# Five edge loops written out with constant waits, and the attention loops' target one-hots moved from GpSimd to VectorE

## The chip, the cores and the metric

The kernel runs on one core of a Trainium2 chip. The metric is the device time of one execution, in microseconds. Engines are named as in the profile: PE is TensorE's matmul, PEld its weight load, DVE is VectorE, ACT is ScalarE, POOL is GpSimd, SP is SyncE, which here only issues DMAs.

## The reference

A graph of 3125 nodes (64 scalars and 32 vectors each) and 50,000 edges, sorted by target node, goes through four equivariant message-passing layers, all in float32.

- Layers 0 and 3 are attention layers. Per edge, the source's and the target's transformed features are added, multiplied by edge weights (from 16 or 64 edge attributes) in a tensor product with the edge's direction, put through dense layers to get one logit per head (4 or 8 heads) and values, and a softmax over the edges of each target weights the values before they are summed per target.
- Layers 1 and 2 are convolution layers: edge weights from a two-layer MLP, a tensor product with gathered features, a plain sum per node.
- Between them are per-node normalizations and linear layers. Layer 3's edge weights also need two layer-normalized hidden layers per edge ("radial" below), which are computed in a loop of their own.

## The kernel before

Edges are placed, in a first phase, into groups of 256 slots (two rows, u = 0 and 1, on 128 partitions) such that a group holds edges of one block of 125 nodes alone. There are NG = 220 groups. Five loops run over the groups, in this order: the attention loop of layer 0, the loops of layers 1 and 2 (`late_edges`), the radial loop (`radial_hidden`), and the attention loop of layer 3. Between them stand per-node phases, which have no such loop and which the change leaves alone.

In each loop every engine has its own program, a list of stages with lags: in body i an engine does, in a fixed order, stage A for group i, stage B for group i - 2, and so on. What one engine needs of another it waits for on a counting semaphore. `steps` (L106) runs the bodies: the first few are written out, the middle ones stand in a hardware loop (`Fori`) whose body holds 4 groups (RING) or, in the attention loops, 6 (DEEP), and the last ones are written out again. In the hardware loop group numbers are registers, so each wait's target is worked out in registers; a `sem_inc` on a semaphore that nobody reads (`gate`, `pe_gate`, `dve_gate`, `sp_gate`) gives such a wait an instruction to sit on. In layer 0's attention loop a `part` is interleaved in the first 25 iterations (150 groups): SP loads and POOL scatters the edges' source-ordered copies that layer 1 will read (L1344, eight scatters per three groups).

The attention loop (`attention_edges`) in POOL's body i, in order:

- `gather` (L1304): two indirect DMAs that fetch the sources' features of group i; it waits for the group's rows (`row_in`) and for the buffer (`tensored`).
- `one_hot` (L1328): two `tensor_scalar` compares that make the one-hot matrix of the targets of group i, 128 x 125 for each u; it waits for `row_in` and for `summed`, the PE total that last read this buffer (group i - 6).
- `add_target` (L1315): two indirect DMAs that add the targets' features onto the gathered ones of group i - 1.
- `split` (L1288 to L1295): four small operations that cut the logits of group i - 3 into three bfloat16 parts, after DVE has made them (`logited`).

DVE's body i has `tensor` (group i - 2, its first instruction is L1714 in layer 0 and L1724 in layer 3; it waits for `whole`, the landing of `add_target`, and for `weighed`, the PE edge weights), `locate`, `argue`, `add`, `logits` (i - 3), `weight`, `maxima` (i - 4, L1794), and in layer 0 `second_product` (i - 3). `argue` and `maxima` contain the reads of a block number into a register (`value_load`) that stay as they are.

PE's body has `front` (i - 1), which transposes the one-hots and waits for `hots`; `turn_first` (L1394), the maxima's spreads (L1485), `edge_weights` (L1387), `dense`, `fetch` (L1498), `turn_logits` (L1434, waits for `parted`, the end of `split`) and last `total` (L1510, i - 5), whose end is `summed`. In layer 0 the second product's transposes and the value matmuls come in between.

What sets the order of the work is this order of stages on each engine, and the buffers: six per attention group (two in some places), four rows in the other loops.

Of the kernel before, what the change touches and what calls it, by code (L numbers as in the profile page):

```python
# [9 lines left out]
ALU = mybir.AluOpType  # L10
# [9 lines left out]
PB, NB = 125, 25  # L20
EP, EC = 125, 400
GE = 256
NG = E // GE + NB
# [74 lines left out]
def group(j, c, lag, ring=RING, count=NG):  # L98


    g = ring * j + (c - lag)
    if isinstance(g, int) and not 0 <= g < count:
        return None
    return g, (c - lag) % ring, j + (c - lag) // ring


def past(g, n):

    return g >= n if isinstance(g, int) else True
# [319 lines left out]
class NodeLinear:  # L429

    def __init__(self, k, width, fill, fills, slices, evacs, products, outs):
        self.k, self.fill, self.fills, self.slices = k, fill, fills, slices
        self.evacs, self.products, self.outs = evacs, products, outs
        self.staged, self.turned, self.copied, self.multiplied, self.stored, self.gate = (
            k.sem(n) for n in ("staged", "turned", "copied", "multiplied", "stored", "gate"))
# [23 lines left out]
    def pe(self, pe):  # L459
        evacs, outs = len(self.evacs), len(self.outs)  # L460

        def body(j, c):
            g = group(j, c, 0, 2, NB)
            if g:
                b, s, _ = g
                pe.wait_ge(self.staged, self.fills * b + self.fills)
                if past(b, 2):
                    pe.wait_ge(self.copied, evacs * b - evacs)
                pe.sem_inc(self.gate, 1)
                for n, (lo, hi) in enumerate(self.slices):  # L470
                    last = pe.transpose(self.pt[s][0:hi - lo, n, 0:PB], self.stage[s][:, lo:hi],
                                        self.k.const("ident", PB)[:, 0:PB])
                last.then_inc(self.turned, 1)
            g = group(j, c, 1, 2, NB)
            if g:
# [4 lines left out]
                pe.sem_inc(self.gate, 1)  # L480
# [215 lines left out]
def late_edges(k, tag, rows_dram, width, block_of, gather_col, local_col, y_cols, silu, acc):  # L696
# [6 lines left out]
    with k.phase(tag), nc.Block() as block:  # L703
# [13 lines left out]
        (cleared, hots, turned, copied, hidden, silued, weighed, multiplied, summed, added, gate,  # L717
         compared, tanhed, sp_gate) = (
            k.sem(n) for n in ("cleared", "hots", "turned", "copied", "hidden", "silued", "weighed",
                               "multiplied", "summed", "added", "gate", "compared", "tanhed",  # L720
                               "sp_gate"))
        view = rows_dram.rearrange("(g p u) w -> g p u w", p=128, u=2)

        @block.sync
        def _(sp):
            def body(j, c):
                g, s, r = group(j, c, 0)
                if past(g, RING):
                    sp.wait_ge(hots, g - RING + 1)
                    sp.wait_ge(turned, g - RING + 1)  # L730
                    sp.sem_inc(sp_gate, 1)
                    sp.wait_ge(gathered[s], r * 32)
                sp.sem_inc(sp_gate, 1)
                sp.dma_start(rows[s][:], view[ds(g, 1)].rearrange("a p u w -> p (a u) w"))\
                    .then_inc(row_in[s], 16)
            steps(sp, body, 0)

        @block.gpsimd
        def _(pool):
            def body(j, c):  # L740
                at = group(j, c, 0)
                if at:
# [4 lines left out]
                    pool.sem_inc(gate, 1)  # L747
# [7 lines left out]
                if at:  # L755
# [4 lines left out]
                    pool.sem_inc(gate, 1)  # L760
# [44 lines left out]
        def _(pe):  # L805
            fc1, fc2 = (k.wt(f"{tag[0:2]}_fc{n}") for n in (1, 2))

            def body(j, c):
                at = group(j, c, 0)
                if at:  # L810
# [4 lines left out]
                    pe.sem_inc(gate, 1)  # L815
# [5 lines left out]
                if at:  # L821
# [6 lines left out]
                    pe.sem_inc(gate, 1)  # L828
# [14 lines left out]
                if at:  # L843
                    g, s, r = at
                    pe.wait_ge(copied, g + 1)
                    pe.sem_inc(gate, 1)
# [3 lines left out]
                if at:  # L850
# [4 lines left out]
                    pe.sem_inc(gate, 1)  # L855
# [76 lines left out]
def radial_hidden(k, tag):  # L932
# [3 lines left out]
    with k.phase(tag), nc.Block() as block:  # L936
# [14 lines left out]
        turned, copied, ones, gate, sp_gate = (  # L951
            k.sem(n) for n in ("turned", "copied", "ones", "gate", "sp_gate"))
# [9 lines left out]
        def _(sp):  # L962
            def body(j, c):
                at = group(j, c, 0)
                if at:
                    g, s, r = at
                    if past(g, RING):
                        sp.wait_ge(turned, g - RING + 1)
                        sp.sem_inc(sp_gate, 1)
# [3 lines left out]
                if at:  # L973
                    g, s, r = at
                    sp.wait_ge(silued[1], g + 1)
                    sp.sem_inc(sp_gate, 1)
# [19 lines left out]
        def _(pe):  # L996
            pe.wait_ge(ones, 3 + 2 + RING)

            def turn(at):
# [4 lines left out]
                pe.sem_inc(gate, 1)  # L1004
# [5 lines left out]
            def multiply(n, at):  # L1010
# [9 lines left out]
                pe.sem_inc(gate, 1)  # L1020
# [6 lines left out]
            def flip(n, at):  # L1027
# [4 lines left out]
                pe.sem_inc(gate, 1)  # L1032
# [120 lines left out]
def later(g, n):  # L1153

    return min(g + n, NG) if isinstance(g, int) else g + n


def attention_edges(k, tag, heads, keys, head_w, acc):
# [10 lines left out]
    with k.phase(tag), nc.Block() as block:  # L1169
# [49 lines left out]
         weighted, summed, added, gate, rowed, log_turned, dve_gate, pe_gate,  # L1219
         sp_gate, parted, prepared, padding) = (  # L1220
# [4 lines left out]
                "added", "gate", "rowed", "log_turned", "dve_gate", "pe_gate",  # L1225
                "sp_gate", "parted", "prepared", "padding"))
# [20 lines left out]
        def _(sp):  # L1247
            def body(j, c):
# [5 lines left out]
                sp.sem_inc(sp_gate, 1)  # L1254
                sp.dma_start(rows[s][:], view[ds(g, 1)].rearrange("a p u w -> p (a u) w"))\
                    .then_inc(row_in[s], 16)
                if not first:
                    if past(g, DEEP):
                        sp.wait_ge(weighed, g - DEEP + 1)
                    sp.sem_inc(sp_gate, 1)  # L1260
# [3 lines left out]
            def source_rows(j, c):  # L1264
# [6 lines left out]
                sp.sem_inc(sp_gate, 1)  # L1271
# [7 lines left out]
        def _(pool):  # L1279
            def split(at):  # L1280
# [6 lines left out]
                pool.sem_inc(gate, 1)  # L1287
# [4 lines left out]
                pool.sem_inc(gate, 1)  # L1292
# [4 lines left out]
            def gather(at):  # L1297
# [4 lines left out]
                pool.sem_inc(gate, 1)  # L1302
# [7 lines left out]
            def add_target(at):  # L1310
                g, s, r = at
                pool.wait_ge(gathered[s], r * 32 + 32)
                pool.sem_inc(gate, 1)
# [7 lines left out]
            def one_hot(at):  # L1321
                g, s, r = at
                pool.wait_ge(row_in[s], r * 16 + 16)
                if past(g, DEEP):
                    pool.wait_ge(summed, g - DEEP + 1)
                pool.sem_inc(gate, 1)
# [11 lines left out]
            def place_sources(j, c):  # L1338
                n = c // 3
                if c % 3 == 0:  # L1340
                    pool.wait_ge(src_in[n], j * 48 + 48)
                    pool.sem_inc(gate, 1)
# [11 lines left out]
        def _(pe):  # L1354
# [3 lines left out]
            def front(at):  # L1358
# [5 lines left out]
                pe.sem_inc(pe_gate, 1)  # L1364
# [9 lines left out]
            def edge_weights(at):  # L1374
# [8 lines left out]
                pe.sem_inc(pe_gate, 1)  # L1383
# [14 lines left out]
            def turn_first(at):  # L1398
# [7 lines left out]
                pe.sem_inc(pe_gate, 1)  # L1406
                turn(ten[0], turned1)

            def dense(at):
# [6 lines left out]
                pe.sem_inc(pe_gate, 1)  # L1416
# [9 lines left out]
            def turn_logits(at):  # L1426
# [5 lines left out]
                pe.sem_inc(pe_gate, 1)  # L1432
# [5 lines left out]
            def turn_second(at):  # L1438
                g, s, r = at
                if first:  # L1440
# [3 lines left out]
                    pe.sem_inc(pe_gate, 1)  # L1444
                    turn(ten[1], turned2)

            def values(at):

                g, s, r = at
                if first:  # L1450
# [3 lines left out]
                    pe.sem_inc(pe_gate, 1)  # L1454
# [10 lines left out]
            def maxima(at):  # L1465
# [5 lines left out]
                pe.sem_inc(pe_gate, 1)  # L1471
                spread_pairs(0, 2)

            def more_maxima(at):

                g, s, r = at
                if not first:
                    pe.wait_ge(evac1, later(g, 3))
                    pe.sem_inc(pe_gate, 1)
# [10 lines left out]
            def fetch(at):  # L1490
# [4 lines left out]
                pe.sem_inc(pe_gate, 1)  # L1495
# [7 lines left out]
            def total(at):  # L1503
# [4 lines left out]
                pe.sem_inc(pe_gate, 1)  # L1508
# [107 lines left out]
        def _(dve):  # L1616
# [42 lines left out]

            def product(a, b, cvec, dvec, xvec, y0, y, m, sem, base):  # L1660
# [121 lines left out]
            def maxima(at):  # L1782
# [6 lines left out]
                for n in range(heads):  # L1789
                    if n % 2 == 0:  # L1790
                        dve.wait_ge(spread, g * PAIRS + n // 2 + 1)
                        dve.sem_inc(dve_gate, 1)
# [853 lines left out]
```

## Time and profile before

| | us |
|---|---|
| median of 3 runs (9680.76 to 9693.28) | 9690.01 |
| profiled execution, its own time | 9676.98 |
| its span | 9675.1 |

| engine | busy us | share of the span |
|---|---|---|
| PE | 7379.3 | 76% |
| PEld | 6269.9 | 65% |
| DVE | 6534.4 | 68% |
| POOL | 6196.3 | 64% |
| ACT | 3532.0 | 37% |

The shares are means over phases with different limits, so the profile is read loop by loop. The loops take, from the first to the last group's mark on DVE: layer 0's attention 2904.4 us (797.8 to 3702.2), layer 1's 949.3, layer 2's 948.2, the radial loop 724.2, layer 3's attention 2542.3; all else together is some 1600 us. "Idle before" an instruction is time in which its engine ran nothing; "issue" as its cause means that no semaphore event in the profile explains it: the engine's sequencer was busy or waiting with something that the profile does not count as work (register arithmetic, branches, code that is being fetched, waits that are put on such instructions).

### The profile page before, as it was taken

The numbers are of one execution on the slowest core, as the hardware profiler recorded it, in microseconds if no ns is written. First come the engines' busy times: TensorE is split into PE (matmuls) and PEld (weight loads), VectorE is DVE, ScalarE is ACT, GpSimd is POOL, SyncE is SP. The second block draws the span as 40 slices with busy tenths as digits, with TensorE's granted clock in tenths as the row PEclk, the third lists the DMA queues.
The fourth block names the chain that finished last, engine by engine and source line by source line (L and its number), as shares of the span: only waits on it lengthen the run. The fifth ranks groups of instructions, "written<-read, shape, count | busy, mean of one in ns | idle before, by whom it ended". The sixth has DMA issues, their size and how long they took to land. (4 is left out here: it accounts for less than half of the span.)

```text
span 9675.1 us, 192193 instructions
## 1 busy us (share of the span) xinstructions
PE 7379.3 (76%) x41668; PEld 6269.9 (65%) x41668; DVE 6534.4 (68%) x25462; ACT 3532.0 (37%) x10585; POOL 6196.3 (64%) x7538
## 2 busy tenths in 40 slices
PE   0305787777888888999989997788777777777776
PEld 0204677767777776777767776677666666666665
DVE  4405777777788886555566665566777777777773
ACT  0002233232333332555556664688322222222222
POOL 6877888888876662777647773344566666666650
PEclk9999888888889996999989997555677777777775
DMA  5332222222221121222212221111222222222220
GB/s 199 79 61 46 45 45 45 45 45 45 45 41 34 35 34 23 53 54 54 49 43 59 59 59 27 48 48 48 47 43 41 43 42 43 42 42 43 42 36 9
DMA packets 684781, 468.52 MB, mean 48 GB/s; under 512 B 312707, under 2 KB 641592, under 8 KB 684003
## 3 DMA queue, kind: packets, MB, share of 16 engines
q0 software_dynamic: 256000, 249.17, 14.5%
q1 hardware_dynamic: 418178, 188.98, 8.2%
q10 hardware_dynamic: 10078, 25.68, 0.7%
q14 instruction: 478, 3.92, 0.1%
q8 instruction: 47, 0.77, 0.0%
HBM read 364.19 MB, written 97.24 MB: 48 GB/s over the span
## 5 line engine op out<-in xcount | busy, mean ns | idle before, releaser
L1315 POOL DMA_INDIRECT l_edges_message<-target_table,l_edges_rows x880 | 1422.3, 1616 | 207.5 <-issue 202.2
L839 PE MATMUL l_edges_sums<-l_edges_prod,l_edges_hot 128*125 128x192 f32 (+1 forms) x7040 | 1173.3, 320 | 8.2 <-issue 7.7
L1304 POOL DMA_INDIRECT l_edges_message<-message_table,l_edges_rows x880 | 900.9, 1024 | 399.6 <-issue 366.9
L1585 ACT ACTIVATE l_edges_logits_turned<-l_edges_head_logits 12x256 bf16<-12x256 f32 (+1 forms) x440 | 163.9, 373 | 2604.8 <-PE l_edges_head_logits L1434 2604.8
L839 PEld LDWEIGHTS l_edges_sums<-l_edges_prod,l_edges_hot 128*125 128x125 f32 x7040 | 1088.4, 188 | 10.3 <-issue 10.3
L1394 PE MATMUL l_edges_turned<-k_consts,l_edges_tensor_product 128*128 128x128 f32 x5280 | 797.1, 301 | 376.7 <-DVE l_edges_tensor_product L1688 190.0
L749 POOL DMA_INDIRECT l_edges_message<-message_table,l_edges_rows x880 | 871.6, 990 | 257.3 <-issue 209.5
L1328 POOL TENSOR_SCALAR l_edges_hot<-k_consts,l_edges_rows 128x125 f32<-128x125 f32 x880 | 613.3, 704 | 658.8 <-issue 652.2
L1420 PE MATMUL l_edges_dense<-l_edges_dense_v,l_edges_tensor_turned 128*128 128x128 f32 x5280 | 976.0, 335 | 0.0
L1394 PEld LDWEIGHTS l_edges_turned<-k_consts,l_edges_tensor_product 128*128 128x128 f32 x5280 | 668.1, 155 | 448.7 <-issue 447.0
L1420 PEld LDWEIGHTS l_edges_dense<-l_edges_dense_v,l_edges_tensor_turned 128*128 128x128 f32 x5280 | 908.7, 246 | 72.3 <-issue 61.7
L799 ACT ACTIVATE l_edges_hot<-l_edges_hot,l_edges_rows 128x125 f32<-128x125 f32 x3080 | 936.5, 390 | 5.0 <-POOL l_edges_hot L762 5.0
L1555 ACT ACTIVATE l_edges_tensor_turned<-l_edges_turned 128x1024 f32<-128x1024 f32 x660 | 671.8, 1018 | 372.7 <-PE l_edges_turned L1394 370.2
L1387 PE MATMUL l_edges_weights<-k_weights,l_edges_features 16*128 16x224 f32 (+1 forms) x1760 | 549.2, 442 | 307.3 <-DVE l_edges_group_max L1794 295.7
L762 POOL TENSOR_SCALAR l_edges_hot<-k_consts,l_edges_rows 128x125 f32<-128x125 f32 x880 | 527.3, 606 | 326.5 <-PE l_edges_sums L839 217.8
L1344 POOL DMA_INDIRECT rows_by_src<-l_edges_src_rows,l_edges_src_index x400 | 519.3, 1298 | 174.9 <-issue 145.4
L1387 PEld LDWEIGHTS l_edges_weights<-k_weights,l_edges_features 16*128 16x128 f32 (+1 forms) x1760 | 354.4, 223 | 404.8 <-issue 376.8
L646 POOL DMA_INDIRECT rows_by_dst<-place_row_buffer,front_dst_slot x400 | 490.6, 1226 | 168.2 <-issue 121.4
L992 POOL TENSOR_TENSOR l_radial_variance<-l_radial_variance,k_minus_half 128x2 f32<-128x2 f32 x440 | 298.2, 695 | 454.2 <-DVE l_radial_variance L1118 454.2
L1794 DVE CUSTOM_DVE_ANT_0 l_edges_junk<-l_edges_weights,l_edges_off_block 125x256 f32<-125x256 f32 x880 | 338.6, 422 | 247.9 <-issue 128.6
L1460 PE MATMUL l_edges_values<-l_edges_vlin_v,l_edges_tensor_turned 128*128 128x128 f32 x2640 | 485.9, 335 | 0.0
L1460 PEld LDWEIGHTS l_edges_values<-l_edges_vlin_v,l_edges_tensor_turned 128*128 128x128 f32 x2640 | 474.2, 255 | 0.0
(370 smaller groups left out, 18141.6 us busy)
## 6 DMA issues: line engine op xcount, KB each, us to landing
l_edges_rows<-rows_by_dst SPq DMA_DIRECT2D x660, 90.0 KB
l_edges_message<-message_table,l_edges_rows POOLq DMA_INDIRECT x1760
rows_by_dst<-front_pad_d SPq DMA_DIRECT2D x20, 990.0 KB, 17.3
l_radial_rows<-rows_by_dst SPq DMA_DIRECT2D x220, 90.0 KB
place_row_buffer<-in_edge_rows_dram SPq DMA_DIRECT2D x50, 328.1 KB
rows_by_src<-front_pad_s ACTq DMA_DIRECT2D x20, 759.0 KB
l_edges_rows<-rows_by_src SPq DMA_DIRECT2D x220, 69.0 KB
l_edges_message<-target_table,l_edges_rows POOLq DMA_INDIRECT x880, 3.5
```

What stands on the lines that cost most here:

```text
L749: pool.indirect_dma_start(out=msg[s][:, u, :], out_offset=None, in_=k.table, in_offset=bass.IndirectOffsetOnAxis(ap=rows[s][:, u, gather_c ...
L762: last = pool.tensor_scalar(hot[s % 2][:, u, 0, :], k.const("nodes"), rows[s][:, u, local_col:local_col + 1], None, ALU.is_equal)
L799: last = act.activation(hot[s % 2][:, u, y + 4 - n_y, :], one_hot, ACT.Identity, scale=rows[s][:, u, lo_y + y:lo_y + y + 1])
L839: last = pe.matmul(out[0:PB, bank, col:col + n], hot[b][:, u, y, :], m, start=u == 0, stop=u == 1, skip_group_check=True)
L1304: pool.indirect_dma_start(out=msg[s][:, u, :], out_offset=None, in_=k.table, in_offset=bass.IndirectOffsetOnAxis(ap=rows[s][:, u, R_SRC:R_ ...
L1315: pool.indirect_dma_start(out=msg[s][:, u, :], out_offset=None, in_=k.table_dst, in_offset=bass.IndirectOffsetOnAxis(ap=rows[s][:, u, R_DS ...
L1328: last = pool.tensor_scalar(hot[s][:, u, :], k.const("nodes"), rows[s][:, u, R_LDST:R_LDST + 1], None, ALU.is_equal)
L1387: last = pe.matmul(p_w[:, u, 0:WN], feat[s][0:kd, u * 128:u * 128 + 128], wr, start=True, stop=True)
L1394: last = pe.transpose(p_t[:, u, t * 128:t * 128 + 128], src[:, u, t * 128:t * 128 + 128], k.const("ident"))
L1420: pe.matmul(p_d[:, u * DW + 128:u * DW + 256], ten_t[0][:, u, 1 + i, :], dense_v[:, i, :], start=i == 0, stop=i == 2, skip_group_check=True)
L1460: last = pe.matmul(out[:, :, sh - vh:head_w], ten_t[1][:, u, 1 + i, :], vlin_v[:, i, :, :, :].rearrange("p h x q -> p h (x q)"), start=Fal ...
L1555: act.activation(dst[:].rearrange("p u t e -> p u (t e)"), p_t[:], ACT.Copy)\
```

## The change

`steps` writes all bodies out. The `gate` increments, which carried register waits, go. In the attention loops `one_hot` leaves POOL's body, where it stood between `gather` and `add_target`, and becomes the last stage of DVE's body, one `tensor_tensor` compare for both u (250 columns) in place of two `tensor_scalar` compares of 125.

```diff
 def steps(eng, body, lag, ring=RING, count=NG, part=None, until=0):
-    first = -(-(lag + ring) // ring)
-    for j in range(first):
-        for c in range(ring):
-            body(j, c)
-            if part:
-                part(j, c)
-    if part:
-        with eng.Fori(first, until) as j:
-            for c in range(ring):
-                body(j, c)
-                part(j, c)
-        first = until
-    with eng.Fori(first, count // ring) as j:
-        for c in range(ring):
-            body(j, c)
-    for i in range(count - count % ring, count + lag):
+    for i in range(count + lag):
         body(i // ring, i % ring)
+        if part and i // ring < until:
+            part(i // ring, i % ring)
...
@@ attention_edges, pool
-            def one_hot(at):
-                g, s, r = at
-                pool.wait_ge(row_in[s], r * 16 + 16)
-                if past(g, DEEP):
-                    pool.wait_ge(summed, g - DEEP + 1)
-                pool.sem_inc(gate, 1)
-                for u in range(2):
-                    last = pool.tensor_scalar(hot[s][:, u, :], k.const("nodes"),
-                                              rows[s][:, u, R_LDST:R_LDST + 1], None, ALU.is_equal)
-                last.then_inc(hots, 1)
-                for stage, lag in ((gather, 0), (one_hot, 0), (add_target, 1), (split, 3)):
+                for stage, lag in ((gather, 0), (add_target, 1), (split, 3)):
...
@@ attention_edges, vector
+            def one_hot(at):
+                g, s, r = at
+                dve.wait_ge(row_in[s], r * 16 + 16)
+                if past(g, DEEP):
+                    dve.wait_ge(summed, g - DEEP + 1)
+                dve.tensor_tensor(hot[s][:], k.const("nodes").unsqueeze(1).to_broadcast([128, 2, PB]),
+                                  rows[s][:, :, R_LDST:R_LDST + 1].to_broadcast([128, 2, PB]),
+                                  ALU.is_equal).then_inc(hots, 1)
-                                   (maxima, 4), (second_product, 3)):
+                                   (maxima, 4), (second_product, 3), (one_hot, 0)):
```

## Rows read from the trace of the kernel before

**Rows 1.** Windows of the loops: bounds, length, busy time per engine, granted clock, DMA.
```profile
797.80:2846.50 2048.70, 1625.18 (x10400) 1444.33 (x10401) 1583.83 (x6251) 616.85 (x1638) 1651.99 (x1894) 0.88 0.26 45
2846.50:3702.20 855.70, 709.68 (x4840) 628.88 (x4839) 734.12 (x2899) 284.88 (x759) 535.21 (x685) 0.91 0.21 34
3875.30:4824.60 949.30, 948.97 (x5230) 753.99 (x5228) 532.18 (x1527) 517.98 (x1740) 687.16 (x866) 1.00 0.24 53
4962.00:5910.20 948.20, 947.72 (x5224) 752.82 (x5222) 602.68 (x1743) 643.41 (x2172) 686.20 (x865) 1.00 0.25 58
6126.50:6850.70 724.20, 642.60 (x3043) 564.97 (x3042) 494.04 (x2187) 592.83 (x1525) 296.17 (x437) 0.50 0.19 47
6873.00:9415.30 2542.30, 1891.20 (x10448) 1648.30 (x10449) 1997.93 (x8918) 618.09 (x1742) 1632.85 (x2180) 0.79 0.23 42
```
**Rows 2.** Windows of L1714 alone, layer 0: length, busy (count of bodies), clock, DMA.
```profile
956.30:2846.30 1890.00, 58.41 (x138) 0.87 0.26 45
2846.30:3597.30 751.00, 25.03 (x60) 0.91 0.20 34
```
**Rows 3.** POOL's groups by line, 956.7 to 2770: count | busy, mean ns | idle before.
```profile
L1344 POOL DMA_INDIRECT rows_by_src<-l_edges_src_rows,l_edges_src_index x355 | 462.0, 1301 | 156.0 <-issue 129.5 <-DVE l_edges_tensor_product L1672 9.1 <-DVE l_edges_prod L1717 7.3
L1315 POOL DMA_INDIRECT l_edges_message<-target_table,l_edges_rows x264 | 435.1, 1648 | 62.7 <-issue 61.9 <-DVE l_edges_logits L1768 0.8
L1328 POOL TENSOR_SCALAR l_edges_hot<-k_consts,l_edges_rows 128x125 f32<-128x125 f32 x264 | 161.6, 626 | 4.8
```
**Rows 4.** Waits of DVE, 956.7 to 2846.5: us, times, longest.
```profile
DVE l_edges_prod L1714 <- DMA l_edges_message<-target_table,l_edges_rows: 154.5, 82, 3.7
```
**Rows 5.** Timeline of DVE, layer 0: a body after the loop's branch, start us, us.
```profile
1507.02 0.42 DVE L1714 TENSOR_TENSOR l_edges_prod<-l_edges_weights,l_edges_message 128x256 f32<-128x256 f32 x1 [3.15 <-issue]
...
1508.69 0.35 DVE L1675 TENSOR_TENSOR l_edges_dot_terms<-l_edges_prod,l_edges_rows 128x192 f32<-128x192 f32 x1
1508.95 0.75 DVE L1677 TENSOR_TENSOR l_edges_cross_terms<-l_edges_prod,l_edges_rows 128x576 f32<-128x576 f32 x1
1509.62 0.55 DVE L1680 TENSOR_TENSOR l_edges_tensor_product<-l_edges_prod,l_edges_rows 128x384 f32<-128x384 f32 x1
```
**Rows 6.** Timeline of DVE, layer 0's written-out end: two bodies' first instructions.
```profile
3679.57 0.42 DVE L1714 TENSOR_TENSOR l_edges_prod<-l_edges_weights,l_edges_message 128x256 f32<-128x256 f32 x1
...
3690.91 0.41 DVE L1714 TENSOR_TENSOR l_edges_prod<-l_edges_weights,l_edges_message 128x256 f32<-128x256 f32 x1
```
**Rows 7.** Windows of L1724 alone, layer 3's hardware loop.
```profile
7000.50:9382.50 2382.00, 59.48 (x204) 0.79 0.23 42
```
**Rows 8.** Waits of DVE, 7000.9 to 9382.8.
```profile
DVE l_edges_tensor_product L1724 <- issue: 103.1, 33, 3.3
DVE l_edges_exp_arg L1814 <- ACT l_edges_logits_turned L1585: 81.8, 92, 1.5
DVE l_edges_tensor_product L1724 <- DMA l_edges_message<-target_table,l_edges_rows: 74.5, 100, 1.8
```
**Rows 9.** Timeline of layer 3, four links of one chain in one body.
```profile
7026.17 0.83 PE L1510 MATMUL l_edges_values<-l_edges_exp,l_edges_hot 128*125 128x168 f32 x4
...
7027.21 1.34 POOL L1328 TENSOR_SCALAR l_edges_hot<-k_consts,l_edges_rows 128x125 f32<-128x125 f32 x2 [1.46 <-issue]
...
7030.63 1.57 POOL L1315 DMA_INDIRECT l_edges_message<-target_table,l_edges_rows  x1 [0.31 <-issue]
...
7034.63 0.29 DVE L1724 TENSOR_TENSOR l_edges_tensor_product<-l_edges_weights,l_edges_message 128x128 f32<-128x128 f32 x1 [0.36 <-DMA l_edges_message<-target_table,l_edges_rows]
```
**Rows 10.** Timeline of DVE, layer 3's written-out start: two bodies' first instructions.
```profile
6945.36 0.29 DVE L1724 TENSOR_TENSOR l_edges_tensor_product<-l_edges_weights,l_edges_message 128x128 f32<-128x128 f32 x1 [1.60 <-DMA l_edges_message<-target_table,l_edges_rows]
...
6955.63 0.29 DVE L1724 TENSOR_TENSOR l_edges_tensor_product<-l_edges_weights,l_edges_message 128x128 f32<-128x128 f32 x1
```
**Rows 11.** Waits in the radial loop, 6150 to 6830.
```profile
POOL l_radial_variance L992 <- DVE l_radial_variance L1118: 400.1, 206, 2.0
DVE l_radial_centred L1123 <- POOL l_radial_variance L992: 214.4, 412, 0.7
```

More of the change, by code:

```diff
@@ L101, in group @@
     g = ring * j + (c - lag)
-    if isinstance(g, int) and not 0 <= g < count:
+    if not 0 <= g < count:
         return None
@@ L107, in past @@
 def past(g, n):
-    return g >= n if isinstance(g, int) else True
+    return g >= n
 def steps(eng, body, lag, ring=RING, count=NG, part=None, until=0):
-    first = -(-(lag + ring) // ring)
-    for j in range(first):
-        for c in range(ring):
-            body(j, c)
-            if part:
-                part(j, c)
-    if part:
-        with eng.Fori(first, until) as j:
-            for c in range(ring):
-                body(j, c)
-                part(j, c)
-        first = until
-    with eng.Fori(first, count // ring) as j:
-        for c in range(ring):
-            body(j, c)
-    for i in range(count - count % ring, count + lag):
+    for i in range(count + lag):
         body(i // ring, i % ring)
+        if part and i // ring < until:
+            part(i // ring, i % ring)
 class Kernel:
@@ L433, in __init__ @@
         self.evacs, self.products, self.outs = evacs, products, outs
-        self.staged, self.turned, self.copied, self.multiplied, self.stored, self.gate = (
-            k.sem(n) for n in ("staged", "turned", "copied", "multiplied", "stored", "gate"))
+        self.staged, self.turned, self.copied, self.multiplied, self.stored = (
+            k.sem(n) for n in ("staged", "turned", "copied", "multiplied", "stored"))
         self.stage = [k.sb(f"stage{c}", [PB, width]) for c in range(2)]
@@ L716, in late_edges @@
         gathered = [k.sem(f"gathered{s}") for s in range(RING)]
-        (cleared, hots, turned, copied, hidden, silued, weighed, multiplied, summed, added, gate,
-         compared, tanhed, sp_gate) = (
+        (cleared, hots, turned, copied, hidden, silued, weighed, multiplied, summed, added,
+         compared, tanhed) = (
             k.sem(n) for n in ("cleared", "hots", "turned", "copied", "hidden", "silued", "weighed",
-                               "multiplied", "summed", "added", "gate", "compared", "tanhed",
-                               "sp_gate"))
+                               "multiplied", "summed", "added", "compared", "tanhed"))
         view = rows_dram.rearrange("(g p u) w -> g p u w", p=128, u=2)
@@ L950, in radial_hidden @@
         out_done = [k.sem(f"out_done{s}") for s in range(RING)]
-        turned, copied, ones, gate, sp_gate = (
-            k.sem(n) for n in ("turned", "copied", "ones", "gate", "sp_gate"))
+        turned, copied, ones = (
+            k.sem(n) for n in ("turned", "copied", "ones"))
         mul, cent, squared, vard, powed, normed, flipped, affined, silued = (
@@ L1003, in turn @@
                     pe.wait_ge(copied, g)
-                pe.sem_inc(gate, 1)
                 for u in range(2):
@@ L1019, in multiply @@
                     pe.wait_ge(cent[n], g - 1)
-                pe.sem_inc(gate, 1)
                 for u in range(2):
@@ L1031, in flip @@
                     pe.wait_ge(affined[n], 2 * g)
-                pe.sem_inc(gate, 1)
                 for u in range(2):
@@ L1153, in later @@
 def later(g, n):
-    return min(g + n, NG) if isinstance(g, int) else g + n
+    return min(g + n, NG)
 def attention_edges(k, tag, heads, keys, head_w, acc):
@@ L1218, in attention_edges @@
          squashed, logited, turned2, evac2, valued, spread, maxed, renewed, fetched, argued, exped,
-         weighted, summed, added, gate, rowed, log_turned, dve_gate, pe_gate,
-         sp_gate, parted, prepared, padding) = (
+         weighted, summed, added, rowed, log_turned, parted, prepared, padding) = (
             k.sem(n) for n in (
@@ L1224, in attention_edges @@
                 "spread", "maxed", "renewed", "fetched", "argued", "exped", "weighted", "summed",
-                "added", "gate", "rowed", "log_turned", "dve_gate", "pe_gate",
-                "sp_gate", "parted", "prepared", "padding"))
+                "added", "rowed", "log_turned", "parted", "prepared", "padding"))
         view = k.by_dst.rearrange("(g p u) w -> g p u w", p=128, u=2)
@@ L1363, in front @@
                     pe.wait_ge(copied, NF * g)
-                pe.sem_inc(pe_gate, 1)
                 if first:
@@ L1507, in total @@
                     pe.wait_ge(added, g * 2)
-                pe.sem_inc(pe_gate, 1)
                 for u in range(2):
```

30 lines of the change are left out of this document (removed).

## The prediction

> **What bounds the kernel now.** I read the table of windows first, one window per loop [rows 1]. The loops of layers 1 and 2 have PE busy for 948.97 of 949.30 us and 947.72 of 948.20 at full granted clock: nothing but PE counts there. The radial loop has no full engine: PE 89% at the lower clock, DVE 68%, POOL 41%. Its waits [rows 11] show POOL waiting 400 us for DVE and DVE 214 us for POOL, with no branch or register work among them: a two-engine cycle in which each waits for the other's arithmetic. The two attention loops are where no engine is full and the change acts, so I split each by what limits it.
>
> Layer 0's loop has two paces [rows 2]: 1890.0 / 138 = 13.70 us a group while the source copies are placed (the first 150 groups), 751.0 / 60 = 12.52 after. In the first part the groups of POOL [rows 3] say why. Over 132 groups the scatters cost (462.0 + 156.0) / 132 = 4.68 us a group with the idle time before them, the target gathers 3.77, the one-hots (161.6 + 4.8) / 132 = 1.26; the idle time is of a kind that precedes every indirect DMA, and POOL's stages follow each other with no wait for another engine worth the name. POOL is the limit, and the wait list of DVE agrees: 154.5 us for the landing of the target gather [rows 4]. In the second part POOL has room (535 of 856 us) and DVE is the limit: busy 734 of 856 [rows 1], and most of the rest is the gap at the loop's branch, 3.15 us once in six groups [rows 5]. Where the same bodies are already written out, two of them stand 3690.91 - 3679.57 = 11.34 us apart [rows 6].
>
> Layer 3's loop takes 2382.0 / 204 = 11.68 us a group [rows 7]. Its DVE waits [rows 8], per group: 0.51 at the branch, 0.40 for ACT's copy of the logits, 0.37 for the target gather. The last is a chain [rows 9]: PE's total ends at 7027.00, POOL, idle for 1.46 us, starts the one-hots at 7027.21, then come the target gathers, of which the second starts at 7030.63, and DVE's next body can start at 7034.63, after 0.36 us of waiting for that landing. POOL's one-hots wait for a buffer that `total` frees, and the gathers queue behind them. A written-out body without such a wait at its end took 6955.63 - 6945.36 = 10.27 us [rows 10]; 11.68 less the three waits is 10.40, about the same.
>
> **The change part by part.** The sum goes against the profiled execution's own 9676.98 us, which is 13 below the median.
>
> *One-hots off POOL, placing part.* Per group POOL loses 1.26 us. The first target gather then follows a DMA and not a compare, and gets the 0.31 us gap that the second has now [rows 9], where the mean of both is 62.7 / 264 = 0.24 [rows 3], so 0.17 before the first: +0.14. Net 1.12, pace 12.58. DVE's pace with its new stage (next part) is 11.7 to 11.9, so POOL stays the limit. 150 x 1.12 = -168 us. Bounds: 0 if POOL's pace is not made of its own instructions, and 150 x (13.70 - 11.66) = -306 if DVE alone were left.
>
> *The one-hot on DVE.* The trace has no such compare; the nearest are elementwise operations of two SBUF inputs. From start to start 192 columns take 8.95 - 8.69 = 0.26 us, 576 take 0.67 [rows 5]; 250 lie at 0.26 + 58 x 1.07 ns = 0.32 us. It ends DVE's body. Its waits are old: `row_in` was asked for three bodies earlier, and `summed` of group i - 6 is what `add` waited for in the same body, so nothing stands behind it. PE's `front` wants it one body later, in layer 0 after a set of transposes, in layer 3 while PE is still on the last body's total. Where DVE is the limit it costs 0.32 a group, at least 0 (a body that ends in a wait), and I take all of it.
>
> *Layer 0, after the placing.* The branch gap and the register work go: 11.34 [rows 6], + 0.32 = 11.66. I add 0.2 for bodies in which PE is late; 11.86 against 12.52, over the 64 groups that are in the loop: -42. Bounds: -13 (only 3.15 / 6 = 0.53 goes, 0.32 comes) and -76 (the compare hidden). In the placing part the gap is already covered by POOL.
>
> *Layer 3.* The branch wait (0.51) goes, and the wait for the target gather (0.37) with its cause: POOL's gathers no longer queue behind `summed`. What is late next is PE's chain to ACT's logits (0.40); I leave half of it. 10.27 + 0.32 + 0.20 = 10.79 against 11.68, over 204 groups: -182. Bounds: -39 (only the branch goes and the compare comes: 0.51 - 0.32 = 0.19) and -288 (10.27, compare hidden).
>
> *Gates, register work and branches elsewhere.* In layers 1 and 2 PE's sequencer runs ahead of a full array, so 0; the cover would be gone only if PE had gaps, of which there are 0.8 us in 1897. Radial: 0, the cycle's links are arithmetic. Bound for both: a branch of the short bodies costs at most a few tenths of a us once in four groups, all hidden.
>
> The Trainium skill (Runtime: NRT & Kernel Launch, section Instruction fetch mechanics) says that a taken branch whose target is outside the fetched window stalls for a fetch, and that straight code is fetched ahead, mostly hidden. The 3.15 us at the branch fits, and the written-out bodies show no such gap; were its "mostly hidden" false for 220 groups in a row, the last rival below would hold.
>
> The Trainium skill (GPSIMD Engine Reference, section Specifications) says that POOL's SBUF interface is shared with VectorE and is contended by instructions with two SBUF inputs, which the new compare is. No run here shows it by itself. If it held POOL for the whole 0.32 us in each placing group, the sum would be 48 us worse, 9333.
>
> **Sum.** 9677 - 168 - 42 - 182 = 9285; on the medians' scale 9298. I give 9290.
>
> **The rivals.**
>
> *Layer 3 keeps its waits* (9457). PE's granted clock there is 0.79 [rows 1], a mixture of both levels, and PE's lateness takes the place of the branch: only the lower bounds hold outside the placing, 9677 - 168 - 13 - 39. For it: DVE already waits for ACT in 92 of 204 bodies [rows 8]. Against: the branch gap idles PE too, and the one-hot takes up part of such waits.
>
> *POOL does not speed up* (9453). If a queue behind the indirect DMAs sets the placing's pace, the 1.26 us turns into idle time: 9677 - 42 - 182. For: 156 us of unexplained idle time before the scatters [rows 3]. Against: after the placing POOL does the rest of its body with room to spare.
>
> *The compare is hidden everywhere* (9145): the far bounds, 9677 - 168 - 76 - 288. For: body ends with waits. Against: the 11.34 us body has none.
>
> *Straight code is not fetched in time* (9820, slower). Place: every engine. Price: DVE's gap is 3.15 us for a body of 2899 / 70 x 6 = 248 DVE instructions [rows 1, 5]; if each 248 instructions of straight code cost that, PE in layers 1 and 2 has 20,904 of them, 84 x 3.15 = 265 us, all on the path; DVE keeps its gaps in layer 3 (103) and after the placing (35); PE's 30,576 in these two stretches make 388 us, of which I count a third, 129. 9285 + 532 = 9817. It decides for slower when a stretch costs over 392 / 532 x 3.15 = 2.3 us. For: no loop so far has run more than some ten bodies straight. Against: the written-out bodies at both ends [rows 6, 10] have no such gap.
>
> **How the numbers follow.** Forecast 60%; layer 3 keeps its waits 18%; POOL not faster 8%; compare hidden 9%; straight code slow 4%; the rest, no change by cancellation, 1%. A measurement of this kernel tells some 0.2% (19 us) from no change. All but the last two are faster: 0.94 faster, 0.02 within 0.2%, 0.04 slower. The forecast's own range is 9210 to 9390 (its three terms half as sure as their bounds); with the two rivals near 9455 the range is 9190 to 9465, which leaves out the two extremes and little of the forecast.
>
> **What would show it.** Right: L1714 at about 12.6 us a group in the placing part with POOL's row full, 11.9 after it, L1724 at 10.8 in layer 3, no 3-us gap before either; no wait of DVE for the target gather in layer 3; layers 1 and 2 and the radial loop within 5 us of before; a compare of about 0.4 us on DVE whose next instruction starts 0.32 us after it. Wrong: 13.7 a group in the placing with idle POOL; L1724 at 11.3 or more; gaps "issue" of microseconds at regular counts of instructions on PE or ACT; `front` on PE waiting for `l_edges_hot`.

## The result, and the profile after

The changed kernel takes 9078.41 us (median of 4 runs, 9073.24 to 9087.16) against 9691.65 for the kernel before, a ratio of 0.937 (95% interval 0.935 to 0.939). The forecast was 9290 with a range from 9190 to 9465. The sign and the places of the gain were right, its size was not: 613 us for 392, and the time lies below the range.

The windows of the loops after, in the order and with the columns of [rows 1]; each covers the same groups.

```profile
794.80:2610.10 1815.30, 1536.04 (x10409) 1362.12 (x10410) 1614.42 (x6400) 617.48 (x1638) 1492.31 (x1595) 0.92 0.29 51
2610.10:3408.50 798.40, 693.58 (x4829) 613.91 (x4828) 739.81 (x2967) 285.26 (x759) 427.99 (x548) 0.94 0.23 37
3581.60:4530.90 949.30, 946.97 (x5218) 752.22 (x5216) 531.87 (x1525) 516.96 (x1733) 685.19 (x864) 1.00 0.24 54
4668.30:5616.50 948.20, 945.36 (x5212) 751.25 (x5211) 601.16 (x1741) 643.24 (x2168) 684.35 (x862) 1.00 0.26 59
5832.80:6557.00 724.20, 639.20 (x3034) 572.30 (x3033) 491.93 (x2180) 592.28 (x1521) 295.37 (x437) 0.50 0.20 47
6576.30:8816.00 2239.70, 1758.37 (x10453) 1531.21 (x10454) 2027.78 (x9136) 605.66 (x1742) 1403.89 (x1744) 0.83 0.27 48
```

Set beside [rows 1]: the placing part went from 2048.7 to 1815.3 us (-233, forecast -168), the rest of layer 0 from 855.7 to 798.4 (-57, forecast -42), layer 3 from 2542.3 to 2239.7 (-303, forecast -182). The span fell by 602.3; the 9 that are left lie in everything else. For layers 1 and 2 and the radial loop I took windows of the old length: PE still fills the first two, and the radial loop has the same counts to within some ten instructions and still the lower clock throughout. Their lengths show better from the first to the last start of one line: 956.0 us before and 955.5 after for layer 1 (PE's L839, after the change L817), 955.8 and 955.8 for layer 2, 727.5 and 730.1 for the radial loop (VectorE's L1118 and L1089).

The first instruction of VectorE's body in layer 0, for the placing and after it (length, busy time with the count of bodies, granted clock, DMA), the answer to [rows 2]; then in layer 3, to [rows 7].

```profile
937.50:2610.10 1672.60, 57.87 (x138) 0.92 0.29 51
2610.10:3305.00 694.90, 24.64 (x60) 0.94 0.22 38
```
```profile
6696.40:8785.40 2089.00, 57.72 (x204) 0.83 0.27 48
```

That is 1672.6 / 138 = 12.12 us a group (before 13.70, forecast 12.58), 694.9 / 60 = 11.58 (12.52; 11.86) and 2089.0 / 204 = 10.24 (11.68; 10.79). Between experiments I compare paces over the same 136, 60 and 204 bodies of each kernel; over them the kernel before has 13.71, 12.44 and 11.68, the changed one 12.13, 11.58 and 10.24.

GpSimd's lines in 136 groups of the placing part, the answer to [rows 3], and VectorE's wait for the target gather there (us, times, longest), to [rows 4]:

```profile
L1294 POOL DMA_INDIRECT rows_by_src<-l_edges_src_rows,l_edges_src_index x364 | 477.6, 1312 | 95.6 <-issue 81.2 <-DVE l_edges_prod L1665 8.8 <-DVE l_edges_tensor_product L1620 2.4
L1277 POOL DMA_INDIRECT l_edges_message<-target_table,l_edges_rows x272 | 433.1, 1592 | 82.9 <-issue 82.9
```
```profile
DVE l_edges_prod L1662 <- DMA l_edges_message<-target_table,l_edges_rows: 52.7, 80, 1.6
```

The compares are gone from the list, the target gathers cost (433.1 + 82.9) / 136 = 3.79 us a group for 3.77, and the idle time ahead of the scatters fell from 156.0 / 132 = 1.18 to 95.6 / 136 = 0.70.

VectorE's waits in layer 3, the first lines of the list that answers to [rows 8]:

```profile
DVE l_edges_exp_arg L1761 <- issue: 37.1, 168, 0.6
DVE l_edges_exp_arg L1761 <- ACT l_edges_logits_turned L1524: 32.2, 36, 1.3
DVE l_edges_junk L1741 <- issue: 20.4, 132, 0.2
```

Branch and target gather have left it, as forecast. The end of a body there, with the new compare:

```profile
7197.98 0.17 DVE L1755 TENSOR_SCALAR l_edges_running_max<-l_edges_new_max 125x8 f32 x1
7198.06 0.42 DVE L1604 TENSOR_TENSOR l_edges_hot<-k_consts,l_edges_rows 128x250 f32<-128x250 f32 x1
7198.40 0.28 DVE L1672 TENSOR_TENSOR l_edges_tensor_product<-l_edges_weights,l_edges_message 128x128 f32<-128x128 f32 x1
```

It is busy for 0.42 us, and the next body starts 0.34 later: the size forecast (0.4 and 0.32).

### The profile page after: what moved, and what is told of

The parts are those of the page before. It is cut to its first block and busy times, and to the rows that moved or that the text cites. A ratio compares the mean times of both kernels' runs of the same rounds, so it can differ in the third digit from the quotient of the medians.

```text
span 9072.8 us, 155495 instructions
## 1 busy us (share of the span) xinstructions
PE 7137.0 (79%) x41668; PEld 6060.5 (67%) x41668; DVE 6597.4 (73%) x25901; ACT 3523.9 (39%) x10585; POOL 5692.5 (63%) x6658
## 5 line engine op out<-in xcount | busy, mean ns | idle before, releaser
L1277 POOL DMA_INDIRECT l_edges_message<-target_table,l_edges_rows x880 | 1519.1, 1726 | 267.9 <-issue 267.6
L817 PE MATMUL l_edges_sums<-l_edges_prod,l_edges_hot 128*125 128x192 f32 (+1 forms) x7040 | 1172.9, 320 | 8.0 <-DVE l_edges_prod L876 7.8
L817 PEld LDWEIGHTS l_edges_sums<-l_edges_prod,l_edges_hot 128*125 128x125 f32 x7040 | 1088.0, 188 | 10.2 <-issue 9.6
L1342 PE MATMUL l_edges_turned<-k_consts,l_edges_tensor_product 128*128 128x128 f32 x5280 | 729.9, 284 | 249.7 <-ACT l_edges_tensor_turned L1494 182.5
L1366 PE MATMUL l_edges_dense<-l_edges_dense_v,l_edges_tensor_turned 128*128 128x128 f32 x5280 | 909.7, 318 | 0.0
L1366 PEld LDWEIGHTS l_edges_dense<-l_edges_dense_v,l_edges_tensor_turned 128*128 128x128 f32 x5280 | 827.7, 227 | 64.8 <-issue 61.7
L1342 PEld LDWEIGHTS l_edges_turned<-k_consts,l_edges_tensor_product 128*128 128x128 f32 x5280 | 614.2, 145 | 305.4 <-issue 229.6
L742 POOL TENSOR_SCALAR l_edges_hot<-k_consts,l_edges_rows 128x125 f32<-128x125 f32 x880 | 527.3, 606 | 330.9 <-PE l_edges_sums L817 330.4
L1335 PE MATMUL l_edges_weights<-k_weights,l_edges_features 16*128 16x224 f32 (+1 forms) x1760 | 483.8, 398 | 262.0 <-DVE l_edges_group_max L1741 253.0
L1253 POOL CAST l_edges_logit_parts<-l_edges_logits 128x8 bf16<-128x8 f32 (+1 forms) x440 | 192.8, 438 | 758.5 <-DVE l_edges_logits L1716 758.5
L757 ACT ACTIVATE l_edges_features<-l_edges_turned 64x256 f32<-64x256 f32 x440 | 166.1, 378 | 790.2 <-PE l_edges_turned L796 790.2
L833 PE MATMUL l_edges_weights<-k_weights,l_edges_hidden 64*128 64x224 f32 x1760 | 452.5, 376 | 13.5 <-DVE l_edges_hidden L850 13.5
```

The source lines that it names most:

```text
L742: last = pool.tensor_scalar(hot[s % 2][:, u, 0, :], k.const("nodes"), rows[s][:, u, local_col:local_col + 1], None, ALU.is_equal)
L817: last = pe.matmul(out[0:PB, bank, col:col + n], hot[b][:, u, y, :], m, start=u == 0, stop=u == 1, skip_group_check=True)
L1277: pool.indirect_dma_start(out=msg[s][:, u, :], out_offset=None, in_=k.table_dst, in_offset=bass.IndirectOffsetOnAxis(ap=rows[s][:, u, R_DS ...
L1335: last = pe.matmul(p_w[:, u, 0:WN], feat[s][0:kd, u * 128:u * 128 + 128], wr, start=True, stop=True)
L1342: last = pe.transpose(p_t[:, u, t * 128:t * 128 + 128], src[:, u, t * 128:t * 128 + 128], k.const("ident"))
L1366: pe.matmul(p_d[:, u * DW + 128:u * DW + 256], ten_t[0][:, u, 1 + i, :], dense_v[:, i, :], start=i == 0, stop=i == 2, skip_group_check=True)
```

## The experiments

Paces are given as placing / rest of layer 0 / layer 3, in us a group. Beside these runs the kernel before took 9676 to 9684 us, and ratios are to that. The edits are shown shortened.

**Each half alone: straight_pool_hot and loops_dve_hot.**

```
  straight_pool_hot, against the changed kernel:
-   VectorE: (second_product, 3), (one_hot, 0)
+   GpSimd:  (gather, 0), (one_hot, 0), (add_target, 1), (split, 3)
  loops_dve_hot, against the kernel before:
-   GpSimd:  (gather, 0), (one_hot, 0), (add_target, 1), (split, 3)
+   VectorE: (second_product, 3), (one_hot, 0)
```

> The loops written out, without gates, as in the changed kernel, but the one-hots stay on GpSimd. Theory 1 (the straight code and the gates that go with the loops carry more than half of the gain; the one-hot's move carries only GpSimd's 1.14 us a group while the sources are placed and the wait for the target gather in layer 3): placing about 13.2 us a group, layer 0 after it about 11.4, layer 3 about 10.8; in all 9078 + 150 x 1.14 - 70 x 0.16 + 204 x 0.54 = about 9350 us. Rival (the one-hot's move carries nearly all; straight code gives back only the branch gap, 0.51 us x 204 + 0.53 x 64 = 138): about 9550 us, layer 3 at 11.2.

Measured: 9364.93 us, 0.967 (0.966 to 0.969); 13.14 / 11.47 / 10.87.

> The kernel before, loops and gates kept, with only the one-hots moved to VectorE. Theory 1: placing 13.70 - 1.14 = 12.56 us a group, layer 0 after it 12.5 + 0.16 = 12.65, layer 3 11.68 - 0.37 + 0.16 = 11.47; in all 9692 - 171 + 10 - 43 = about 9490 us. Rival (the move carries nearly all of the gain): 9692 - (613 - 138) = about 9215 us, layer 3 near 10.7.

Measured: 9473.34 us, 0.978 (0.977 to 0.980); 12.76 / 12.67 / 11.37.

Both came out by theory 1. The straight code alone gives 319 us, the move alone 210, both together 605 (9683.65 - 9078.41): 76 more than the sum. Most of that is layer 3, where the paces fall by 0.80, 0.31 and 1.44: 0.33 x 204 = 67 us. With straight code alone VectorE's wait for the target gather there, 74.5 us in [rows 8], grows:

```profile
DVE l_edges_tensor_product L1673 <- DMA l_edges_message<-target_table,l_edges_rows: 135.7, 136, 2.3
```

Part of what the branch gave back (61 of 103 us) went into the wait that the move takes away. After the placing the move alone costs: 12.67 for 12.44.

**The order or the engine: pool_hot_last.**

```
- ((gather, 0), (one_hot, 0), (add_target, 1), (split, 3))
+ ((gather, 0), (add_target, 1), (split, 3), (one_hot, 0))
```

> The run straight_pool_hot (loops written out, one-hots on GpSimd) with the one-hot moved to the end of GpSimd's body, behind the target gathers and the split. Theory 1 (what the move to VectorE gave in layer 3 is the order on GpSimd: the target gathers no longer queue behind a compare that waits for PE's total): layer 3 at 10.0 to 10.3 us a group and no wait of VectorE for the target gather, the placing part still at 13.1; in all about 9365 - 0.7 x 204 = 9220 to 9250 us. Rival (it is the engine: the compares' time on GpSimd, and what they take from VectorE): layer 3 stays at 10.8 to 10.9, about 9365 us.

Measured: 9204.18 us, 0.951 (0.949 to 0.952); 13.15 / 11.30 / 10.24. The window of the first instruction of layer 3's 204 bodies (its edges take in one more):

```profile
6824.50:8913.20 2088.70, 59.65 (x205) 0.83 0.27 48
```

VectorE's wait for the target gather is gone with the compare still on GpSimd. The total lies some 16 us under theory 1's, partly because the rest of layer 0 gained too (11.47 to 11.30). In layer 3 what counted was that the gathers no longer stand behind a compare that waits for PE, the chain of [rows 9]. And VectorE's whole compare more or less changes nothing there: 10.24 in both. After the placing it does: 11.58 - 11.30 = 0.28 us.

**The price of a compare: dve_hot_twice.**

```
+ dve.tensor_tensor(twin, nodes, rows_ldst, is_equal)
  dve.tensor_tensor(hot[s], nodes, rows_ldst, is_equal)
```

> The changed kernel with VectorE's compare done twice a group, the first time into a tile that nobody reads. Theory 1 (the compare costs only 0.12 to 0.2 us a group, because at the body's end it takes the place of about 0.2 us in which VectorE waited anyway; a second one finds nothing to fill and costs its whole 0.33 us from start to start): layer 3 10.57 us a group, layer 0 after the placing 11.91, the placing part 0 to 0.15 more; in all 9078 + 0.33 x 274 = about 9168, up to 9190 us. Rival (a compare costs 0.12 wherever it stands, because PE's pace decides): about 9110 us.

Measured: 9167.18 us, 0.948 (0.946 to 0.949); 12.11 / 11.91 / 10.59. A second compare costs 0.33 after the placing and 0.35 in layer 3, nothing in the placing part. The total is theory 1's, but its ground is half wrong: after the placing the first compare costs 0.28, close to its length; in layer 3 it costs nothing.

**The gates: dve_gate and pool_gate.**

```
  dve_gate:
  dve.wait_ge(spread, g * PAIRS + n // 2 + 1)
+ dve.sem_inc(dve_gate, 1)
  pool_gate:
  pool.wait_ge(src_in[n], j * 48 + 48)
+ pool.sem_inc(gate, 1)        # and in gather, add_target, twice in split
```

> The changed kernel with one thing put back: the semaphore increment on VectorE ahead of the maxima (twice a body in layer 0, four times in layer 3). Theory 1 (this gate made the idle time of 0.43 to 0.59 us before the first of the maxima, of which 0.15 to 0.24 is left after the change): layer 3 slower by 0.28 to 0.39 us a group (57 to 80 us), layer 0 after the placing by 0.35 x 64 = 22 us, the placing part by 0 to 40 us, since VectorE has 0.38 us a group of waiting there; in all 9160 to 9220 us. Rival (the idle time went because the one-hot and with it the mask come earlier, or because the register work is gone): 9070 to 9090 us.

Measured: 9102.24 us, 0.940 (0.938 to 0.942); 12.22 / 11.81 / 10.24. A miss: the gate costs 0.23 after the placing, 0.09 in it, nothing in layer 3.

> The changed kernel with the five semaphore increments of GpSimd's body put back (gather, target gather, two in the split, one in the placing). Theory 1 (these made the 0.35 us a group that went between the last operation of the split and the first scatter): placing part slower by up to 0.35 x 150 = 52 us and the split's own steps as before, nothing after it, where GpSimd has room; 9110 to 9135 us. Rival (that time was register work and the loop's own, not the gates): 9070 to 9090 us.

Measured: 9120.96 us, 0.942 (0.940 to 0.943); 12.45 / 11.60 / 10.24. As theory 1 had it: 0.32 us a group, in the placing part alone (0.02 after it), 43 us in all. The idle time ahead of the scatters is back by 134.9 / 136 - 0.70 = 0.29:

```profile
L1299 POOL DMA_INDIRECT rows_by_src<-l_edges_src_rows,l_edges_src_index x363 | 475.2, 1309 | 134.9 <-issue 93.7 <-DVE l_edges_prod L1670 16.5 <-DVE l_edges_tensor_product L1625 10.0
```

**What limits each stretch now: placing_spread, loads_in_maxima, and both.**

```
  placing_spread:
- for col in ((0, 1, 2), (3, 4, 5), (6, 7))[c % 3]:   # 150 bodies
+ for col in (2 * (i % 4), 2 * (i % 4) + 1):          # 200 bodies
  loads_in_maxima:
- blk = value_load(block_of_dst[g])       # ahead of the maxima; locate ahead of argue
+ if n == 1: blk = value_load(block_of_dst[g])
+ if n == 2 and g >= 1: locate((g - 1,))
```

> The changed kernel with the 400 scatters of the source copies issued two a group over 200 groups, not sixteen every six groups over 150. Theory 1 (GpSimd's own instructions set the placing part's pace, VectorE's set the rest): GpSimd has 12.1 - 0.67 x 1.62 = 11.0 us a group, under VectorE's 11.58, so layer 0 runs at 11.6 to 11.7 throughout; 220 x 11.65 = 2563 against 2614, in all about 9028 us. Rival (the scatters slow the loop wherever they run, by what they share with the gathers): 9070 to 9090 us.

Measured: 8989.35 us, 0.929 (0.927 to 0.931); 11.58 / 11.59 / 10.24. With the scatters thinned out GpSimd is no longer the limit, and layer 0 runs at VectorE's pace throughout, as theory 1 had it; the total is 39 us better than it said.

> The changed kernel with VectorE's two loads of a block number into a register moved: both are issued among the maxima instead of ahead of the first of them and ahead of the logits. Theory 1 (the idle time left before these two, 0.17 to 0.24 and 0.23 to 0.34 us a group, is VectorE's own instruction stream: a register load of 0.3 us and what hangs on it, with only some 0.3 us of work queued over it): layer 3 faster by 0.3 to 0.5 us a group, layer 0 after the placing by 0.3 to 0.4, the placing part by at most 0.1; in all 9078 - 0.35 x 274 = about 8980 us. Rival (the two wait for ACT's copy of the logits and for PE's spread matrices, not for the load): 9060 to 9090 us.

Measured: 9043.98 us, 0.935 (0.933 to 0.936); 12.10 / 11.13 / 10.24. Right for layer 0, where 0.45 us a group of VectorE's time was a register load with nothing queued over it, and wrong for layer 3, which does not move.

> The changed kernel with both edits of loads_in_maxima and placing_spread. Theory 1 (in layer 0 VectorE sets the pace once the scatters are spread, and the loads were 0.45 us a group of its idle time): layer 0 at 11.13 to 11.25 us a group throughout, layer 3 unchanged at 10.24; 8989 - 0.4 x 220 = about 8900 us. Rival (GpSimd, with two scatters more or fewer a group, is the limit again just under 11.58): 8960 to 8990 us.

Measured: 8888.70 us, 0.919 (0.917 to 0.921); 11.08 / 11.10 / 10.24, theory 1 in all of it.

**Why layer 3 always takes 10.24: three fillers.**

```
  pe_filler (order of TensorE's stages in layer 3):
- (more_maxima, 4), (edge_weights, 1)
+ (more_maxima, 4), (keep_busy, 2), (edge_weights, 1)   # 3 matmuls 128x256, unread
  spread_loads_filler2 (on loads_and_spread):
+ (maxima, 4), (fill_first, 2), (more_maxima, 4), (keep_busy, 2)   # 2 + 3 matmuls
```

> The changed kernel with three matmuls of 128x256 that nobody reads put into each body of layer 3, ahead of the edge weights, where TensorE waits 1.16 us a group for the maxima. Six kernels with and without a compare, a gate and the loads on VectorE ran layer 3 at 10.24 us a group, with TensorE granted 2.4 and 1.2 GHz by turns (mean 0.83). Theory 1 (TensorE's stretches at 1.2 GHz set that pace, not VectorE): with TensorE busy in that wait the granted clock rises above 0.9 and the pace falls to that of VectorE's undisturbed bodies, 10.05: 204 x 0.19 = 39 us less, about 9040 us. Rival (the pace is a chain through both engines, maxima, edge weights, dense, fetch, logits, whatever the clock): the extra work lengthens the chain, 10.3 to 10.6 us a group, 9090 to 9150 us.

Measured: 9093.44 us, 0.939 (0.938 to 0.941); layer 3 at 10.37, its clock at 0.94 for 0.83. No gain: the time is the rival's. 131 of the 204 bodies took at most 10.15 us, and those with a long stretch at 1.2 GHz up to 11.98.

> loads_and_spread with the extra matmuls of pe_filler in layer 3. Theory 1 (TensorE's stretches at 1.2 GHz set layer 3's pace): layer 3 at the pace of the undisturbed bodies of loads_in_maxima, 9.71; 204 x 0.53 = 108 us under loads_and_spread, about 8795 us. Rival (the chain through both engines): layer 3 at 10.3 or more, no faster than loads_and_spread.

Measured: 8887.76 us, 0.918 (0.917 to 0.920); layer 3 at 10.24 once more, clock 0.91. Three bodies in a row, as windows of their first instruction (the granted clock is the third figure from the end):

```profile
6998.80:7010.10 11.30, 0.28 (x1) 0.75 0.27 51
7010.10:7019.90 9.80, 0.29 (x1) 0.94 0.23 43
7019.90:7029.80 9.90, 0.28 (x1) 1.00 0.27 50
```

The slow body is the one with a long stretch at 1.2 GHz; 54 of 204 bodies were over 11 us, the others mostly 9.7 to 10.1. In time this too is the rival's result.

> spread_loads_filler with two more matmuls that nobody reads, in TensorE's other wait of each body of layer 3 (0.8 us a group, for ACT's copy of the turned products). In that run and in pe_filler the granted clock of layer 3 rose from 0.83 to 0.91 and 0.94, bodies without a stretch at 1.2 GHz took 9.70 and 10.05 us, and those with one 11.3 and 11.6. Theory 1 (those stretches alone hold layer 3 above VectorE's pace): with both waits filled the clock stays above 0.97 and nearly all bodies take 9.7 us: 204 x 0.5 = 100 us under loads_and_spread, about 8790 us. Rival (extra matmuls lengthen the slow bodies by what they save in the others, or the chain through both engines is as long as 10.2): 10.2 us a group or more, 8885 us or more.

Measured: 8806.50 us, 0.910 (0.908 to 0.911), 82 us under loads_and_spread and the fastest of all. The windows of layer 3's bodies, in loads_and_spread and here:

```profile
6505.30:8593.60 2088.30, 57.71 (x204) 0.83 0.27 48
6505.70:8508.10 2002.40, 57.87 (x204) 1.00 0.28 51
```

With both of TensorE's waits filled it was granted 2.4 GHz, no body took more than 10.15 us, and the pace is 2002.4 / 204 = 9.82. The matmuls added are only more work; what they changed in its favour is the clock. So in loads_and_spread TensorE's stretches at 1.2 GHz held layer 3 at 10.24, and not VectorE. The changed kernel was not run with both waits filled.

## Why the prediction was right in kind and wrong in size

On the spans the gain was 602 us for 392. Of the 210 that were missed, 65 lie in the placing part, 15 in the rest of layer 0, 121 in layer 3 and 9 elsewhere.

**Placing: right mechanism, one term left out.** GpSimd was the limit, and the compares' 1.26 us went from it with the target gathers as dear as before. The step that failed is "in the placing part the gap is already covered by POOL": it priced the written-out code at nothing where GpSimd limits, and took all of the 1.18 us ahead of the scatters as fixed. The runs split the 0.46 us a group by which the pace was missed (12.58 - 12.12). The move alone gave 13.71 - 12.76 = 0.95, less than the 1.12 forecast for it. Writing the loops out gave another 12.76 - 12.13 = 0.63, forecast as nothing: 0.32 of it are GpSimd's gates (pool_gate), and 0.31 were not separated (VectorE's gate, which costs 0.09 there by itself, register work and the loop's branch).

**The compare: sized right, placed wrong in layer 3.** After the placing it costs 0.28 us (forecast 0.32), on a body of 11.30 without it (forecast 11.34); the 0.2 us added for a late PE did not come, and 11.58 follows. That 11.34 came so near is in part luck: it is one body, with the gates in it, and its neighbours took 11.80 and 11.31. Nor was most of VectorE's idle time there the gap at the branch, as the prediction read it. Of 751.0 - 638.8 = 112 us in 60 bodies the branch had 32.0, and more stood ahead of the maxima, where a gate sat:

```profile
DVE l_edges_junk L1794 <- issue: 35.3, 60, 0.7
DVE l_edges_prod L1714 <- issue: 32.0, 10, 3.8
```

In layer 3 the step "where DVE is the limit it costs 0.32 a group" failed in its condition. Kernels without the compare, with it, with a gate more, and with the loads moved all run at 10.24; two compares are needed before VectorE decides (10.59). So 0.32 x 204 = 65 of the 121 us missing there were charged and not paid. I had read the clock of 0.79 as a rival that would make layer 3 slower; that it is what hid the compare is argued from the fillers, which ran on loads_and_spread, and not shown in the changed kernel.

**Layer 3's base: two errors that were one.** The forecast built 10.79 as 10.27 + 0.32 + 0.20, all on VectorE's side. Without the compare on VectorE that is 10.47, where pool_hot_last measured 10.24: 0.23 x 204 = 47 us more of the 121 (the 9 that are left lie in the bodies before and after these 204). The written-out body of [rows 10] had gates in it and gave 10.27 (its neighbours 12.95 and 11.92), and the wait for ACT's logits was nearly as forecast (32.2 / 204 = 0.16 for 0.20), but adding them up presumed that VectorE sets the pace. The chain of [rows 9] was read rightly: pool_hot_last takes its gain without moving anything to VectorE. The result lies even beyond the far bound of 10.27.

**Layers 1 and 2, radial, gates there: right.** All that lies outside the two attention loops moved by 9 us.

**Straight code not fetched in time: did not come.** VectorE has nothing like the gap of 3.15 us left in either loop: its longest idle time without a releaser ahead of a body is 0.8 us in layer 0's placing part, and none is listed in layer 3. The Trainium skill (Runtime: NRT & Kernel Launch, section Instruction fetch mechanics) says that straight code is fetched ahead; here 220 groups in a row bear that out.

**The shared SBUF interface: seen, and cheap.** The Trainium skill (GPSIMD Engine Reference, section Specifications) says that GpSimd's interface is contended by VectorE instructions with two SBUF inputs, and the trace agrees. The target gathers cost no more (3.79 us a group for 3.77), but in the placing part none of them runs beside the new compare. The last operation of the split does, in 65 of 136 groups, and each time it ends some 0.06 us after the compare:

```profile
973.39 0.41 DVE L1604 TENSOR_TENSOR l_edges_hot<-k_consts,l_edges_rows 128x250 f32<-128x250 f32 x1
973.46 0.39 POOL L1259 TENSOR_TENSOR l_edges_logit_parts<-l_edges_logit_rest,l_edges_logit_parts 128x8 bf16<-128x8 f32 x1
```

In these groups it takes 324 ns on the mean; before the change its median was 201 ns. That is 65 x 0.12 / 136 = 0.06 us a group, some 9 us in 150 groups, for the 48 that the prediction set as the price.

**Open.** Why several different kernels should agree on 10.24 (eight of them between 10.237 and 10.241) while TensorE alternates between its two levels is not settled; shown, in loads_and_spread, is that the pace goes with the stretches. In the seven without fillers the clock is 0.83, while their quick bodies differ: 10.18 us with VectorE's gate, 10.07 in the changed kernel, 9.72 with the loads moved. What the quick bodies gain the slow ones lose. That such a loop falls into step with the alternation would explain it, but no run tests that. In the changed kernel itself both waits were never filled, so how much TensorE's clock costs there alone was not tried; at the pace of its quick bodies the estimate is (10.24 - 10.07) x 204 = 35 us.

## What to carry to other kernels

Before a cost is added to an engine's body, show that this engine sets the pace there: take one instruction out, or double one, and see whether the loop moves. Where a loop is written out, price what leaves the stream of each engine that is a limit, the one that issues the DMAs too (here 0.63 us a group on GpSimd, half of it semaphore steps), and sum the gain stretch by stretch over the limiting engine. A wait that one edit leaves behind may be what the other takes away: two halves that gave 319 and 210 us alone gave 605 together.

## What the runs showed of the hardware that was not expected

Matmuls whose results nobody reads made layer 3 faster, 10.24 to 9.82 us a group on top of loads_and_spread, by keeping TensorE at 2.4 GHz; filling only one of its two waits made nothing faster (10.24 and 10.37), since bodies that then met a long stretch at 1.2 GHz took up to 11.7 and 12.0 us. A semaphore step on GpSimd between waits and DMAs is not free: four a body, and a fifth in every third body, cost 0.32 us a group where GpSimd is the limit. A 128x8 operation of GpSimd, 201 ns at the median before the change, took up to 0.39 us beside VectorE's compare of two SBUF inputs and ended with it.
